# Expert stage of a vision tower: routing weights copied by DMA, the way down two half experts behind the way up, the f16 cast on ScalarE

**Profiler page.** One profiled execution on the slowest core, in us unless ns is written; L12 is line 12 of the kernel. 1 busy time (PEld: TensorE's weight loads), 2 busy tenths in 40 slices (PEclk: granted clock), 3 DMA queues, 4 the chain that ended last, 5 costly groups with the idle time before them and its releaser, 6 DMA issues.

```text
span 684.3 us, 11875 instructions
## 1 busy us (share of the span) xinstructions
PE 556.4 (81%) x4348; PEld 409.1 (60%) x4348; DVE 488.6 (71%) x956; ACT 259.1 (38%) x464; POOL 239.5 (35%) x165
## 2 busy tenths in 40 slices
PE   6899583287899999999999999999987886996425
PEld 5575372166566666666666666666665575864213
DVE  0546778945677777777777777777776688616977
ACT  2356754703122332223222232223223376631734
POOL 6423298720132233222332233322332594100700
PEclk9899855577799999999999999999998795555556
DMA  8420000010112212122121221212100000000000
GB/s 338 186 85 0 2 1 1 0 47 0 47 47 92 76 62 92 46 92 87 51 92 52 85 92 46 92 55 83 46 1 0 1 2 1 3 1 0 0 0 35
DMA packets 7915, 34.94 MB, mean 51 GB/s; under 512 B 1489, under 2 KB 2129, under 8 KB 7377
## 3 DMA queue, kind: packets, MB, share of 16 engines
q1 hardware_dynamic: 7888, 34.59, 15.0%
HBM read 33.98 MB, written 0.61 MB: 51 GB/s over the span
## 4 chain that ended last, share of the span: by engine, by line
PE 46%; DVE 41%; issue 6%; ACT 5%; DMA 1%; DVEq 1%; POOL 0%; SPq 0%; ACTq 0%
PE bank L695 15%; DVE arena L1433 11%; PE bank L706 9%; DVE arena L1435 5%; DVE arena L1424 5%; DVE arena L1430 4%; PE bank L553 2%; PE bank L534 2%; PE bank L673 2%; PE bank L790 2%; PE bank L773 1%; PE bank L525 1%; PE bank L520 1%; PE bank L850 1%; DVE arena L1626 1%
## 5 line engine op out<-in xcount | busy, mean ns | idle before, releaser
L695 PE MATMUL bank<-arena 128*128 128x296 f16 x1560 | 219.4, 291 | 0.8 <-DVE arena L1454 0.8
L447 POOL TENSOR_TENSOR arena<-stage,arena 128x768 f16<-128x768 f32 x64 | 105.6, 1652 | 261.3 <-ACT arena L1061 261.3
L695 PEld LDWEIGHTS bank<-arena 128*128 128x128 f16 x1560 | 153.4, 98 | 45.8 <-issue 1.0
L1078 ACT ACTIVATE arena<-bank 128x296 f32<-128x296 f32 x130 | 54.2, 417 | 252.1 <-PE bank L695 252.1
L706 PE MATMUL bank<-arena 128*128 128x296 f16 x780 | 121.5, 292 | 27.5 <-DVE arena L1435 27.5
L706 PEld LDWEIGHTS bank<-arena 128*128 128x128 f16 x780 | 71.5, 98 | 66.6 <-DVE arena L1435 47.7
L1433 DVE CAST arena<-arena 128x296 f16<-128x296 f32 x130 | 95.4, 734 | 13.3
L1424 DVE TENSOR_TENSOR arena<-arena,bank 128x296 f32<-128x296 f32 x130 | 59.9, 460 | 56.8 <-PE bank L695 51.1
L1430 DVE TENSOR_TENSOR arena<-arena,bank 128x296 f32<-128x296 f32 x128 | 59.2, 462 | 7.1
L1435 DVE TENSOR_TENSOR arena<-arena 128x296 f16<-128x296 f32 x130 | 60.8, 468 | 4.4
L1061 ACT ACTIVATE arena<-stage 128x768 f16<-128x768 f32 x64 | 53.2, 835 | 0.0
(11 more groups left out here) (279 smaller groups left out, 906.3 us busy)
## 6 DMA issues: line engine op xcount, KB each, us to landing
stage<-w_experts SPq DMA_DIRECT2D x32, 768.0 KB, 4.2
arena<-patches SPq DMA_DIRECT2D x3, 576.0 KB, 6.1
l1w<-l_w SPq DMA_DIRECT2D x1, 1536.0 KB, 15.2
wup<-w_up SPq DMA_DIRECT2D x1, 1024.0 KB, 8.5
wraw<-ffn_w SPq DMA_DIRECT2D x1, 1024.0 KB, 12.7
wup<-ffn_w SPq DMA_DIRECT2D x1, 1024.0 KB, 4.9
arena<-tok_w SPq DMA_DIRECT2D x3, 256.0 KB, 4.3
out<-h SPq DMA_DIRECT2D x2, 296.0 KB, 2.6
```

The costliest lines, as they stand in the source:

```text
L447: pool.tensor_tensor(wlo[:, slot, :], w, whi[:, slot, :], ALU.subtract).then_inc(wlo_done, 1)
L695: mm = pe.matmul(dst[:, 0:HT], w[:, slot, w_at], half(x, k, hf), start=n == 0, stop=n == 5)
L1078: a.activation(sg[:, s, :], b[:, 0:HT], ACT.Silu).then_inc(silu_done, 1)
```

**Timings so far.**

- time, median of 3 runs: 685.75 us (684.09 to 686.53)
- span of the profiled execution: 684.3 us
- TensorE matmuls busy: 556.4 us, 81%
- VectorE busy: 488.6 us, 71%
- ScalarE busy: 259.1 us, 38%
- GpSimd busy: 239.5 us, 35%
- weight loads of the experts: 32 of 768 KB

**Computes.**

```python
logits = jnp.einsum('bsh,he->bse', hidden_states.astype(jnp.float32), router_w)
affinity = jax.nn.sigmoid(logits)
top_scores, top_idx = jax.lax.top_k(affinity, K)
top_w = top_scores / (jnp.sum(top_scores, axis=-1, keepdims=True) + 1e-09)
one_hot = jax.nn.one_hot(top_idx, E, dtype=top_w.dtype)
router_mask = jnp.einsum('bske,bsk->bse', one_hot, top_w).astype(hidden_states.dtype)
shared = jnp.einsum('bsi,ih->bsh', jax.nn.silu(hidden_states @ shared_gate_w) * (hidden_states @ shared_up_w), shared_down_w)
...
```

**Modification.** The matmul that copied the routing weights is gone. The transposed weights (64 x 592, f32) are stored to a DRAM tensor once, and SyncE copies the rows of two experts at a time to all 128 partitions, into a ring of four, when VectorE has used the two that stood there; in SyncE's loop this comes ahead of the load of the next expert weights. VectorE multiplies silu by the routing weight, then by up; ScalarE casts the product to f16, and VectorE takes the low part a half expert later. Each half now has two banks of its own, and TensorE does the way down two half experts behind the way up. Ahead of the experts, semaphores of the mLSTM gates are merged, two for many, in the same order of work.

```diff
@@ arena @@
-        mask_hl = take(G * E).bitcast(F16).rearrange("p (g e) -> p g e", g=G)[0:GT]
-        maskT = take(T // 2).bitcast(F16)
+        maskT = take(T)[0:E]
         xhi = take(DC * T // 2).bitcast(F16).rearrange("p (c t) -> p c t", c=DC)
         xlo = take(DC * T // 2).bitcast(F16).rearrange("p (c t) -> p c t", c=DC)
         sg = take(2 * HT).rearrange("p (s t) -> p s t", s=2)
         gu = take(2 * HT).rearrange("p (s t) -> p s t", s=2)
-        act = take(2 * HT).rearrange("p (s t) -> p s t", s=2)
+        gated = take(2 * HT).rearrange("p (s t) -> p s t", s=2)
         ahi = take(HT).bitcast(F16).rearrange("p (s t) -> p s t", s=2)
         alo = take(HT).bitcast(F16).rearrange("p (s t) -> p s t", s=2)
+        mask_ring = take(4 * T, 0).rearrange("p (s t) -> p s t", s=4)
...
@@ sync @@
+            def masks_of(pair, s):
+                sp.dma_start(mask_ring[:, 2 * s:2 * s + 2, :],
+                             mask_rows[pair, :].unsqueeze(0).broadcast_to([128, 2, T])).then_inc(ld_mask[s], 16)
+            sp.wait_ge(maskt_done, 1)
+            sp.wait_ge(maskt_act, 1)
+            sp.dma_start(mask_rows, maskT[:, :]).then_inc(mask_stored, 16)
+            sp.wait_ge(mask_stored, 16)
+            for s in range(2):
+                masks_of(slice(2 * s, 2 * s + 2), s)
             with sp.Fori(0, LOOPS) as it:
                 for s in range(2):
+                    sp.wait_ge(gated_done, it * 8 + 4 * s + 4)
+                    masks_of(bass.ds(it * 4 + 4 + 2 * s, 2), s)
                     sp.wait_ge(wlo_done, it * 4 + 2 * s + 3)
                     sp.dma_start(stage[:, 2 * s:2 * s + 2, :],
...
@@ tensor @@
+            def hidden(slot, hf, n, first=False):
+                if not first:
+                    pe.wait_ge(silu_done, n - 1)
+                into_hidden(bank[4 + 2 * hf], slot, 0, hf, gate_mm)
+                if not first:
+                    pe.wait_ge(gu_done, n - 1)
+                into_hidden(bank[5 + 2 * hf], slot, 256, hf, uproj_mm)
             def down(slot, hf, n, last=False):
                 pe.wait_ge(alo_done, n + 1)
-                s = hf
                 for m in range(DC):
                     w_at = slice(512 + m * 128, 512 + (m + 1) * 128)
                     for i, (w, x) in enumerate(((whi, ahi), (whi, alo), (wlo, ahi))):
-                        mm = pe.matmul(bank[2 * hf + m][:, 0:HT], w[:, slot, w_at], x[:, s, :],
+                        mm = pe.matmul(bank[2 * hf + m][:, 0:HT], w[:, slot, w_at], x[:, hf, :],
                                        start=False, stop=last and i == 2, skip_group_check=True)
                 mm.then_inc(down_mm, 1)
+            def clear(hf):
+                for m in range(DC):
+                    pe.matmul(bank[2 * hf + m][:, 0:HT], zero_w[:, :], half(xhi, 0, 0), start=True, stop=False,
+                              skip_group_check=True)
             pe.wait_ge(wlo_done, 1)
             pe.wait_ge(xlo_done, 2)
-            for i in range(4):
-                pe.matmul(bank[i][:, 0:HT], zero_w[:, :], half(xhi, 0, 0), start=True, stop=False, skip_group_check=True)
-            into_hidden(bank[4], 3, 0, 0, gate_mm)
-            into_hidden(bank[5], 3, 256, 0, uproj_mm)
+            clear(0)
+            hidden(3, 0, 0, first=True)
             pe.wait_ge(aff_done, 1)
-            into_hidden(bank[6], 3, 0, 1, gate_mm)
-            into_hidden(bank[7], 3, 256, 1, uproj_mm)
+            hidden(3, 1, 1, first=True)
+            pe.wait_ge(mask_done, 1)
+            for hf in range(2):
+                for g in range(4):
+                    mm = pe.transpose(bank[2 + hf][0:E, g * GT:(g + 1) * GT], rest[:, 4 * hf + g, :], ident[0:GT, 0:GT])
+                mm.then_inc(maskt_mm, 1)
+            pe.wait_ge(wlo_done, 2)
+            hidden(0, 0, 2)
             down(3, 0, 0)
-            pe.wait_ge(mask_done, 1)
-            pe.wait_ge(act_done, 1)
-            for g in range(G):
-                mm = pe.transpose(bank[4][:, g * 64:g * 64 + 64].bitcast(F16)[:, 0:GT], mask_hl[:, g, :], ident_h[0:GT, 0:GT])
-            mm.then_inc(maskt_mm, 1)
+            hidden(0, 1, 3)
             pe.wait_ge(maskt_done, 1)
-            def four_experts(it, last=False):
-                r = 0
-                for j in range(4):
+            pe.wait_ge(maskt_act, 1)
+            clear(1)
+            down(3, 1, 1)
+            def next_experts(it, count):
+                for j in range(count):
+                    e = (j + 1) % 4
+                    pe.wait_ge(wlo_done, it * 4 + (j + 3))
                     for hf in range(2):
-                        n = it * 8 + (2 * j + hf + 2)
-                        if hf == 0:
-                            pe.wait_ge(wlo_done, it * 4 + (j + 2))
-                        for kind in range(3):
-                            old = r - 4
-                            steps = n - (2 * j + hf) + old // 3
-                            pe.wait_ge((silu_done, gu_done, act_done)[old % 3], steps + 1)
-                            b = bank[4 + r % 4]
-                            if kind == 0:
-                                into_hidden(b, j, 0, hf, gate_mm)
-                            elif kind == 1:
-                                into_hidden(b, j, 256, hf, uproj_mm)
-                            else:
-                                e = it * 4 + j
-                                pe.matmul(b[:, 0:HT], expert_sel[:, bass.ds(e, 1)].broadcast_to([128, 128]),
-                                          maskT[:, hf * HT:(hf + 1) * HT], start=True, stop=True).then_inc(mask_mm, 1)
-                            r += 1
-                        down((j - 1 + hf) % 4, 1 - hf, n - 1, last=last and j == 3 and hf == 1)
+                        n = it * 8 + (2 * j + hf + 4)
+                        hidden(e, hf, n)
+                        down(j % 4, hf, n - 2)
             with pe.Fori(0, LOOPS) as it:
-                four_experts(it)
-            four_experts(LOOPS, last=True)
-            down(3, 1, 2 * E + 1, last=True)
+                next_experts(it, 4)
+            next_experts(LOOPS, 3)
+            for hf in range(2):
+                down(3, hf, 2 * E + hf, last=True)
             layer_norm(2)
...
@@ scalar @@
-            def silu(b, s, n):
+            def silu(hf, n):
                 a.wait_ge(gate_mm, n + 1)
-                a.activation(sg[:, s, :], b[:, 0:HT], ACT.Silu).then_inc(silu_done, 1)
-            silu(bank[4], 0, 0)
-            silu(bank[6], 1, 1)
+                a.activation(sg[:, hf, :], bank[4 + 2 * hf][:, 0:HT], ACT.Silu).then_inc(silu_done, 1)
+            def high(hf, n, first=False):
+                a.wait_ge(gu_done, n + 1)
+                if not first:
+                    a.wait_ge(down_mm, n - 1)
+                a.activation(ahi[:, hf, :], gu[:, hf, :], ACT.Copy).then_inc(ahi_done, 1)
+            silu(0, 0)
+            silu(1, 1)
+            a.wait_ge(maskt_mm, 2)
+            a.activation(maskT[:, HT:2 * HT], bank[3][0:E, 0:HT], ACT.Copy).then_inc(maskt_act, 1)
+            high(0, 0, first=True)
+            high(1, 1, first=True)
             def four_experts(it, last=False):
                 for j in range(4):
                     for hf in range(2):
                         n = it * 8 + (2 * j + hf + 2)
-                        r = 3 * (2 * j + hf)
                         a.wait_ge(gu_done, n - 1)
-                        silu(bank[4 + r % 4], hf, n)
+                        silu(hf, n)
+                        high(hf, n)
...
@@ vector @@
-            def hidden(up_bank, mask_bank, s, n):
-                d.wait_ge(silu_done, n + 1)
-                d.wait_ge(uproj_mm, n + 1)
-                d.tensor_tensor(gu[:, s, :], sg[:, s, :], up_bank[:, 0:HT], ALU.mult).then_inc(gu_done, 1)
-                d.wait_ge(gu_done, n + 1)
-                if mask_bank is None:
-                    d.tensor_copy(act[:, s, :], gu[:, s, :]).then_inc(act_done, 1)
-                else:
-                    d.wait_ge(mask_mm, n - 1)
-                    d.tensor_tensor(act[:, s, :], gu[:, s, :], mask_bank[:, 0:HT], ALU.mult).then_inc(act_done, 1)
-                    d.wait_ge(down_mm, n - 1)
-                d.wait_ge(act_done, n + 1)
-                d.tensor_copy(ahi[:, s, :], act[:, s, :]).then_inc(ahi_done, 1)
-                d.wait_ge(ahi_done, n + 1)
-                d.tensor_tensor(alo[:, s, :], act[:, s, :], ahi[:, s, :], ALU.subtract).then_inc(alo_done, 1)
-            hidden(bank[5], None, 0, 0)
             d.wait_ge(aff_done, 1)
             for g in range(G):
                 ins = d.max(top[:, g, :], aff[:, g, :])
@@ -1446,24 +1455,42 @@
             link(d.tensor_scalar(den[:, 1, :], den[:, 0, :], 1e-9, None, ALU.add))
             link(d.reciprocal(den[:, 2, :], den[:, 1, :]))
             link(d.tensor_tensor(rest[:, :, :], aff[:, :, :], rest[:, :, :], ALU.subtract))
```

(109 more changed lines are left out.)

2 lines of the change are left out of this document (1 added, 1 removed).

**Predicted.** The late weight load was taken to bound the expert stage: 15.0 us a pair instead of 10.64, thirty pairs adding 131 us, plus about 2 us for DRAM and 12 us for clock, giving 831 us, range 780 to 885.

**Effect.** Run time went up by 28.7%.

| | before | after |
|---|---|---|
| time, median of 4 runs | 686.14 us | 882.41 us (879.73 to 883.43) |
| ratio after / before | | 1.287, 95% interval 1.284 to 1.290 |
| span of the profiled execution | 684.3 us | 880.9 us |

The change costs 196 us. First the page after: its clock and DMA slices, then shares of the chain of waits that ended last, then two groups of the expert loop.

The account below looks back on a forecast made before the run.

Parts of the forecast that it names:

- the time from gating to landing: Expert stage, next weight load held until a pair's last gating: 6.2 us with mask copy, load and issue.
- the copy in front: Mask copy of 606 KB on SyncE ahead of the 4.2 us weight load: 1.9 us at 79 GB/s.
- the rest of the pair: Expert pair beside the load wait: two splits, first silu and gating, three more halves, 8.8 us.
- the ring of dependent steps on ScalarE and VectorE: Cast, next half's silu, gating, low part, times up: 2.13 us a half, 4.98 us an expert with one weight split.
- took the cast away as a gain: Expert stage: VectorE's cast listed as removed, with one of 19 matmuls per half and one product; no separate size.
- the 12 us for the clock: TensorE's clock falls with 5 us idle per pair: 0.4 us a pair, 12 us.
- the trip of the routing weights through DRAM: The mask's trip through DRAM adds about 2 us.
- The strongest other side: Expert loop: loads land in time, 4.98 us ring sets pace, 64 experts gain 0.34 us each, 665 us; faster 0.05.
- The prediction's own floor for TensorE: TensorE in the expert loop needs 36/38 of its busy 4.98 us, or 4.7 us an expert.

**Why the prediction was right on the direction and short on the size.**

**The main cause.** The change puts the load of the next expert weights behind a wait for the last gating of a pair of experts (the product with the routing weight on VectorE), in SyncE's single order of issue. ScalarE needs that load 1.2 us after the gating. It then waited 5.17 us in each of 30 pairs, 155 us of the 196 us lost (686.14 us before, 882.41 us after). With the load alone moved ahead of that wait the kernel took 722.25 us, 160 us less. The prediction named this cause and priced the time from gating to landing at 6.2 us; it was 6.40 us. With the weights issued first and the routing copy second, both still late, the kernel took 820.9 us: the copy in front is worth 1.8 us a pair, where the prediction had 1.9. The size agrees, the working only in part: the prediction took the copy's bytes at the rate seen before, while the traces show the load issued 0.6 us later and landing 5.5 instead of 4.3 us after its issue.

The Trainium skill, page "DMA: Bandwidth & Descriptors", section "Rules for kernel authors", says to issue a DMA early and wait on its semaphore late. The run with the load moved ahead agrees, with its 160 us.

**The step that was mis-sized: the rest of the pair.** The prediction had 8.8 us for a pair beside the wait, from free durations of before (0.46 us for a product). Measured is 17.34 - 6.40 = 10.94 us. Once an expert the gating product on VectorE meets GpSimd's split of the weights and takes 1.70 us instead of 0.47 us, twice 1.23 us a pair. With GpSimd's work in the loop cut short and the load early, the kernel took 650.7 instead of 722.25 us, 71.6 us less, and every gating took 0.47 us. With the load kept late and GpSimd's work cut short it took 822.0 instead of 882.41 us, 60 us less. (Cut short means 32 of 768 columns, so these kernels leave out work.) The remaining 0.3 us is the other way: the ring of dependent steps on ScalarE and VectorE without the hold is 4.81 us an expert, not 4.98. The sign was in the profile before, in the cast on VectorE:

```profile
L1433 DVE CAST arena<-arena 128x296 f16<-128x296 f32 x130 | 95.4, 734 | 13.3
```

```profile
301.98 0.32 DVE L1433 CAST arena<-arena 128x296 f16<-128x296 f32 x1
...
304.11 0.46 DVE L1430 TENSOR_TENSOR arena<-arena,bank 128x296 f32<-128x296 f32 x1
...
304.68 1.15 DVE L1433 CAST arena<-arena 128x296 f16<-128x296 f32 x1
```

GpSimd's instruction ran there from 304.01 to 305.65 us. The cast took 1.15 us when it met it and 0.32 us when it did not, and the mean of 734 ns hid both. The prediction took the cast away as a gain and didn't ask which instruction would stand in its place when GpSimd starts.

This term was 2.1 us a pair short, 64 us in 30 pairs, and the forecast of 831 us was 51 us short. The other terms explain the rest: the load landed 0.2 us a pair later than priced (6 us), the 12 us for the clock were not lost, the start and the end of the stage gave some 5 us back, and the prediction had put 2 us on the trip of the routing weights through DRAM. No run shows that last term by itself: VectorE waited once, 6.08 us, for the first copy, and yet the first weight split inside the loop started at 179.40 us, against 180.80 us in the kernel before. The measured 882.41 us lies only 3 us below the top of the stated range, 780 to 885 us. No term of the prediction stood for the hold by GpSimd. That the range was wide enough for it was partly luck, and so were the 12 us for the clock, which made up for part of what was missing.

The Trainium skill, page "SBUF — State Buffer", section "SBUF: two separate sides", says that GpSimd and VectorE share a port pair which the instruction that starts first locks for its whole length, and that an instruction of VectorE with two SBUF inputs contends for it with a GpSimd one that reads SBUF. By that rule the gating, with both inputs in SBUF and started 0.26 us after GpSimd, must wait, and the product with an input in a PSUM bank need not; the traces agree, 1.70 us for the one and 0.46 us for the other, which ran at 304.11 us in the kernel before in the midst of GpSimd's instruction.

**The clock.** The prediction added 0.4 us a pair for TensorE's lower clock. The clock did fall, to 0.50 (1.2 GHz) after an idle of 5.33 us, and was back at 1.00 (2.4 GHz) from 408 us on:

```profile
401.90 1.66 PE L725 MATMUL bank<-arena 128*128 128x296 f16 x6 [5.33 <-DVE arena L1467]
```

```profile
402.00:404.00 2.00, 2.00 (x9) 1.21 (x10) 1.18 (x4) 0.76 (x2) 0.00 (x0) 0.50 0.00 0
...
408.00:410.00 2.00, 2.00 (x18) 1.55 (x16) 1.18 (x4) 0.76 (x2) 0.00 (x0) 1.00 0.00 0
```

But it cost the changed kernel next to nothing, as VectorE, held by GpSimd, was later than TensorE: a pair took 17.34 us, and two experts with the load in time (12.08 us) and the wait of 5.17 us make 17.25. With GpSimd cut short and the late load kept, 822.0 us, ScalarE began to wait for the slow TensorE, and a pair took about 0.5 us more than expected without that.

**The strongest other side.** The prediction said that with loads in time the ring sets 4.98 us an expert and the kernel ends at 665 us. It ends at 722.25 us, slower than before, since the ring with its held product takes 6.04 us an expert. So the change as built loses twice: 160 us by the load, and 37 us by the ring.

**Where the expected gain went.** One matmul of 19 is gone and VectorE has a step less, but ScalarE's cast stood ahead of the silu of the next half expert, so cast, silu, gating, low part and times up ran one after the other. With the cast issued behind that silu, and the load early, the kernel took 622.4 us, and TensorE was busy in 40.00 of 40 us at 4.53 us an expert. The hold by GpSimd was still there and held nobody up. With these two orders put right the change is thus worth about 63 us (685.6 to 622.4 us); its waits hid that. For fairness, with GpSimd cut short the kernel before takes 646.0 us and the changed one with the early load 650.7 us: without the hold the two pipelines are nearly even, so the removed matmul alone brings no gain while ScalarE keeps its order. An estimate of the parts: of the 63 us some 40 are the hold, which costs the kernel before 39.6 us; TensorE is busy without a gap in both the kernel of 646.0 us (38 matmuls in 4.78 us) and the one of 622.4 us (36 in 4.53 us), and these 0.25 us in 64 experts are 16 us. No run tried the order on ScalarE and the removed matmul apart. The prediction's own floor for TensorE, 36/38 of a busy time of 4.98 us, or 4.7 us, was too high: 36 matmuls took 4.53 us, since the busy time of before counts the last matmul ahead of each gap at its full 0.29 us and not at the 0.125 us of the stream.

**What to carry to other kernels.**

An engine that issues DMAs in one order passes each wait on to every transfer behind it: when a new transfer with a late release is put in front of an old one, find who needs the old one and when. Add up the ring of steps that cross two in-order engines, not only each engine's busy time; moving one instruction behind the next silu was worth 100 us here (722.25 to 622.4 us, the second in a single run). And where a group's mean is far from its shortest instance, see what runs beside the long ones, and ask which instruction will stand there after the change.

**What the runs showed of the hardware.**

- A float32 product of VectorE on 128x296 with both inputs in SBUF stood while GpSimd worked on 128x768: 1.70 us against 0.47 us. It began 0.26 us after GpSimd and ended 0.32 us after it. GpSimd's own time didn't change (1.64 us). A cast from float32 to f16 with its single input in SBUF was held too, 1.15 us against 0.32 us; a product with one input in a PSUM bank was not, 0.46 us.
- The profile showed an idle gap of TensorE too short by the tail of the matmul before it: gaps shown as 0.36 us an expert were worth 0.54 us when they were closed.
- Copying two rows of DRAM to all 128 partitions (592 KB) landed 4.2 us after issue, as fast as a plain load of 768 KB alone; put ahead of that load it delayed it by 1.8 us, 0.6 us in its issue and 1.2 us in its landing.
